# Shared expert tiles beside the routing steps of a mixture-of-experts FFN, and two small moves of work on VectorE in a two-layer decoder

### What does this kernel compute?

```python
x = x + L0_attn(layernorm(x))                # a: causal attention
x = x + L0_xattn(layernorm(x), ctx, ...)     # b: cross attention
x = x + L0_ffn(layernorm(x), ...)            # c: int8 activations, ternary weights
x = x + L1_attn(layernorm(x), ...)           # d: 16 heads, scores convolved over the heads
x = x + L1_xattn(ctx, layernorm(x), ...)     # e: latent attention
x = x + L1_ffn(layernorm(x), ...)            # f: mixture of experts

def L1_ffn(hidden, gate_w, w_gate, w_up, w_down, sw_gate, sw_up, sw_down):   # f; E=8, K=2, F=352
    x = hidden.reshape(-1, 256)
    scores = softmax(x @ gate_w.T)
    topk_w, topk_i = lax.top_k(scores, K)
    topk_w = topk_w / (topk_w.sum(-1, keepdims=True) + 1e-20) * 2.5
    combine = zeros((T, E)).at[arange(T)[:, None], topk_i].set(topk_w)
    g = silu(einsum('td,edf->etf', x, w_gate)) * einsum('td,edf->etf', x, w_up)
    y = einsum('te,etd->td', combine, einsum('etf,efd->etd', g, w_down))
    return y + (silu(x @ sw_gate) * (x @ sw_up)) @ sw_down    # two shared experts as one of width 704
```

### What was edited?

Three things change. In stage f the two blocks become one: the pipeline over the tiles begins right after the gate products, and the routing steps run inside it. VectorE picks experts at step 0, TensorE ranks the rows at step 2, VectorE works out the slots at step 2, the experts of the tiles at step 4 (was 0) and the weights at step 6 (was 2), and ScalarE's two exponentials stand at step 4 between its silus. The logits and the ranks now lie in PSUM bank 7, so the down products of the 32 A tiles share bank 6 alone. The scatters begin once the slots are there, and 16 rows of tiles go out for each 13 tiles through the up products (was 8 for 7). In stage c GpSimd instead of VectorE multiplies two scales. In stage d VectorE makes the low parts of three groups of queries between the moves of values, and those of the other five in units 0 to 4 of the main loop.

```diff
@@ stage c, last block
+                    g_eng.tensor_scalar(out2, inv2, gamma[1], 1.0, ALU.mult, ALU.mult).then_inc(out_ready.sem, 1)
...
-                    v.tensor_scalar(out2, inv2, gamma[1], None, ALU.mult).then_inc(out_ready.sem, 1)
@@ stage d, VectorE
-                for j in range(TB):
-                    queries_low(0, j)
                 for k in range(4):
+                    if k < 3:
+                        queries_low(0, k)
                     move_values(0, k, PS[:, k * BANK:(k + 1) * BANK])
 
                 for u in range(ALL + TAIL):
                     b, at = u // U, u % U
                     if u < ALL:
                         maximum(u)
+                    if u < TB - 3:
+                        queries_low(0, u + 3)
@@ stage f
-        CHOSEN, STEPS = 12, 38
+        CHOSEN, PLACED, STEPS = 12, 27, 38
...
         def y_bank(k):
-            return PS[:, (6 + k % 2) * BANK:(6 + k % 2) * BANK + D]
+            bank = 6 + (k % 2 if k > R0 else 0)
+            return PS[:, bank * BANK:bank * BANK + D]
@@ stage f, SyncE: one block, the transfers of the tiles behind those of the weights
+                    if s < R0:
+                        if s % TB == 0:
+                            sp.wait_ge(saved[s // TB].sem, saved[s // TB].at(16))
@@ stage f, GpSimd
                 split_low(g, 0)
...
                 g.wait_ge(rows_cleared.sem, rows_cleared.at(16 * 8))
+                g.wait_ge(route.sem, route.at(PLACED))
                 for t in range(NT):
-                    g.wait_ge(upped.sem, upped.at(7 * t // 8))
+                    g.wait_ge(upped.sem, upped.at(4 + 13 * t // 16))
                     for i in range(2):
                         g.indirect_dma_start(xs[:, :], bass.IndirectOffsetOnAxis(ap=slots[:, i, t:t + 1], axis=0),
                                              X[:, t, :], None).then_inc(spread.sem, 16)
@@ stage f, TensorE (the turns and gate products are now in banks 0 to 3 and 7, at the head of this block)
                 def down(k):
                     t.wait_ge(h_low.sem, h_low.at(k + 1))
-                    y_free(t, k - 2)
+                    y_free(t, k - 1 if k <= R0 else k - 2)
...
+                def rank_rows():
+                    t.wait_ge(const_built.sem, const_built.at(10))
+                    t.wait_ge(route.sem, route.at(CHOSEN))
+                    flat = chosen[:].rearrange("p t e -> p (t e)")
+                    t.matmul(PS[:, 7 * BANK:7 * BANK + (NT + 1) * E], before[:], flat, start=True, stop=False)
+                    for shift in range(1, NT + 1):
+                        last = t.matmul(PS[:, 7 * BANK + shift * E:7 * BANK + (NT + 1) * E], every[:],
+                                        flat[:, 0:(NT + 1 - shift) * E], start=False, stop=shift == NT)
+                    last.then_inc(ranked.sem, 1)
...
                 turn_x(0)
                 for i in range(K + 2):
                     if i + 1 < K:
                         turn_x(i + 1)
+                    if i == 2:
+                        rank_rows()
                     if i < K:
                         up(i)
@@ stage f, ScalarE
+                split_high(a, 0)
                 high_x(0)
                 for i in range(K + 3):
                     if i + 1 < K:
                         high_x(i + 1)
                     if is_routed(i - 3):
                         keep_y(i - 3)
+                    if i == 4:
+                        a.wait_ge(route.sem, route.at(2))
+                        a.activation(scores[:], shifted[:], ACT.Exp).then_inc(route_exp.sem, 1)
+                        a.wait_ge(route.sem, route.at(7))
+                        a.activation(second_exp[:], top[1][:], ACT.Exp).then_inc(route_exp.sem, 1)
@@ stage f, VectorE (pick_experts: the 12 steps up to chosen; place_rows: the 15 steps from rank to slots)
                     if i == 0:
+                        pick_experts()
+                    if i == 2:
+                        place_rows()
+                    if i == 4:
                         place_tiles(v, end)
-                    if i == 2:
+                    if i == 6:
                         weigh_picks(v)
```

More of the change, by code:

```diff
@@ L3353, in stage_expert_ffn, with g_bank, u_bank, y_bank @@
         end = ends[1][:, E // 2:E // 2 + E]
-        CHOSEN, STEPS = 12, 38
+        CHOSEN, PLACED, STEPS = 12, 27, 38
+        def g_bank(k):
+            return PS[:, (k % 2) * BANK:(k % 2) * BANK + F]
+        def u_bank(k):
+            return PS[:, (2 + k % 2) * BANK:(2 + k % 2) * BANK + F]
+        xT_bank = PS[:, 4 * BANK:4 * BANK + D]
+        hT_bank = PS[:, 5 * BANK:5 * BANK + 3 * P]
+        def y_bank(k):
+            bank = 6 + (k % 2 if k > R0 else 0)
+            return PS[:, bank * BANK:bank * BANK + D]
+        def is_routed(k):
+            return R0 <= k < B0
+        def y_free(eng, k):
+            if k >= B0:
+                eng.wait_ge(b_added.sem, b_added.at(k - B0 + 1))
+            elif k >= R0:
+                eng.wait_ge(y_kept.sem, y_kept.at(k - R0 + 1))
+            elif k >= 0:
+                eng.wait_ge(a_added.sem, a_added.at(k + 1))
+        gathered = [T[6], T[2], T[0], T[1]]
         with nc.Block() as block:
@@ L3364, in _ @@
                     load_net(sp, n)
+                for s in range(K + 3):
+                    k = s - 3
+                    if 0 <= k < R0:
+                        sp.wait_ge(a_added.sem, a_added.at(k + 1))
+                        sp.dma_start(rows(kept, k), T[k % 3][:]).then_inc(a_out[k % 3].sem, 16)
+                    if is_routed(k):
+                        r = k - R0
+                        sp.wait_ge(y_kept.sem, y_kept.at(r + 1))
+                        sp.dma_start(rows(ys, r), T[r % 2][:]).then_inc(y_out[r % 2].sem, 16)
+                    if B0 <= k < K:
+                        t = k - B0
+                        sp.wait_ge(b_added.sem, b_added.at(t + 1))
+                        sp.dma_start(rows(result, t), T[3 + t % 3][:]).then_inc(b_out[t % 3].sem, 16)
+                    if s < R0:
+                        if s % TB == 0:
+                            sp.wait_ge(saved[s // TB].sem, saved[s // TB].at(16))
+                        if s >= 3:
+                            sp.wait_ge(a_out[s % 3].sem, a_out[s % 3].at(16 * (s // 3)))
+                        sp.dma_start(T[s % 3][:], rows(kept, s)).then_inc(a_in[s % 3].sem, 16)
+                    if is_routed(s + 3):
+                        r = s + 3 - R0
+                        if r == 0:
+                            sp.wait_ge(spread.sem, spread.at(16 * 2 * NT))
+                        if r >= 3:
+                            sp.wait_ge(x_turned.sem, x_turned.at(s + 1))
+                        sp.dma_start(T[3 + r % 3][:], rows(xs, r)).then_inc(x_in[r % 3].sem, 16)
+                    if B0 <= s < K:
+                        t = s - B0
+                        if t >= 3:
+                            sp.wait_ge(b_out[t % 3].sem, b_out[t % 3].at(16 * (t // 3)))
+                        else:
+                            sp.wait_ge(x_turned.sem, x_turned.at(B0))
+                        sp.dma_start(T[3 + t % 3][:], rows(kept, t)).then_inc(b_in[t % 3].sem, 16)
+                    if s == R0 + 4:
+                        sp.wait_ge(downed.sem, downed.at(R0))
+                        load_net(sp, E + 1)
+                for i in range(3):
+                    sp.wait_ge(b_out[i].sem, b_out[i].at(16 * len(range(i, NT, 3))))
             @block.gpsimd
@@ L3393, in _ @@
                 split_low(g, 0)
[L3395 to L3500, removed]
-                step(v, v.tensor_tensor(first_tile[:], end, tiles[:], ALU.subtract))
-                step(v, v.tensor_scalar(first_row[:], first_tile[:], float(P), None, ALU.mult))
-                step(v, v.tensor_tensor(place_all[:], rank[:, 0:NT, :], per_expert(first_row[:]), ALU.add))
-                for i in range(2):
-                    step(v, v.tensor_tensor(cell[:], pick[i][:], place_all[:], ALU.mult))
-                    step(v, v.tensor_reduce(slot_f[i][:], cell[:], AXIS.X, ALU.add))
-                    step(v, v.tensor_copy(slots[:, i, :], slot_f[i][:]))
@@ L3509, in g_bank @@
-        def g_bank(k):
-            return PS[:, (k % 2) * BANK:(k % 2) * BANK + F]
-        def u_bank(k):
-            return PS[:, (2 + k % 2) * BANK:(2 + k % 2) * BANK + F]
-        xT_bank = PS[:, 4 * BANK:4 * BANK + D]
-        hT_bank = PS[:, 5 * BANK:5 * BANK + 3 * P]
-        def y_bank(k):
-            return PS[:, (6 + k % 2) * BANK:(6 + k % 2) * BANK + D]
-        def is_routed(k):
-            return R0 <= k < B0
-        def y_free(eng, k):
-            if k >= B0:
-                eng.wait_ge(b_added.sem, b_added.at(k - B0 + 1))
-            elif k >= R0:
-                eng.wait_ge(y_kept.sem, y_kept.at(k - R0 + 1))
-            elif k >= 0:
-                eng.wait_ge(a_added.sem, a_added.at(k + 1))
@@ L3533, in stage_expert_ffn @@
-        gathered = [T[6], T[2], T[0], T[1]]
```

(132 more changed lines are left out.)

### What did one profiled run look like?

The page is one execution under the profiler, slowest core; times in us unless marked ns, Lnnn a source line. Parts: engine busy times, 40 slices in busy tenths (PEclk is TensorE's granted clock), DMA queues, the critical chain, the costliest instruction groups (busy, mean ns, idle before and its releaser), DMA issues. The chain is left out here.

```text
span 4029.0 us, 64280 instructions
## 1 busy us (share of the span) xinstructions
PE 3486.7 (87%) x22159; PEld 2789.4 (69%) x22159; DVE 2943.1 (73%) x5980; ACT 2558.7 (64%) x3386; POOL 1824.3 (45%) x1127
## 2 busy tenths in 40 slices
PE   6867623469999999999999999995889899699999
PEld 4645421247777777877777778884667667699999
DVE  4568789868878887788878888884767666464447
ACT  2334445648778887788878888882667666244433
POOL 0034410026655565565555656551767676360005
PEclk9988856689999999999999999996999999699999
DMA  1057700058878887787878878882559468643224
GB/s 49 0 100 131 142 1 1 1 144 147 144 138 148 141 144 140 139 153 137 146 138 141 153 140 153 154 155 54 99 90 172 84 123 139 192 142 96 75 79 145
DMA packets 1571361, 470.22 MB, mean 117 GB/s; under 512 B 1507175, under 2 KB 1565160, under 8 KB 1569768
## 3 DMA queue, kind: packets, MB, share of 16 engines
q1 hardware_dynamic: 1564903, 449.40, 58.8%
q0 software_dynamic: 6144, 16.79, 1.3%
HBM read 49.00 MB, written 39.58 MB: 22 GB/s over the span
## 5 line engine op out<-in xcount | busy, mean ns | idle before, releaser
L2320 DVE TENSOR_REDUCE d_neg_max<-psum 128x1 f32<-128x1024 f32 x512 | 625.0, 1221 | 251.1 <-PE psum L2061 245.4
L2210 ACT ACTIVATE psum<-psum,d_bias 128x1024 f32<-128x1024 f32 x512 | 557.5, 1089 | 341.6 <-DVE d_bias L2324 338.0
L2061 PE MATMUL psum<-d_KH,d_QH 128*128 128x512 f32 x2048 | 683.1, 415 | 24.0 <-DVE d_halves L2329 16.7
L2329 DVE SCALAR_TENSOR_TENSOR d_halves<-psum,d_halves 128x1024 f16<-128x1024 f32 x512 | 623.0, 1217 | 24.7 <-ACT d_halves L2217 21.8
L2061 PE MATMUL psum<-d_KL,d_QH 128*128 128x512 f32 x2048 | 638.2, 393 | 0.0
L2061 PE MATMUL psum<-d_KH,d_QL 128*128 128x512 f32 x2048 | 637.3, 393 | 0.0
L2020 POOL TENSOR_TENSOR d_KC<-d_KC,d_tap_of 128x1024 f32<-128x1024 f32 x126 | 301.7, 2394 | 570.5 <-ACT d_tap_of L2200 570.5
L2217 ACT ACTIVATE d_halves<-psum 128x1024 f16<-128x1024 f32 x512 | 521.2, 1018 | 3.5
L2061 PEld LDWEIGHTS psum<-d_KH,d_QH 128*128 128x128 f32 x2048 | 361.0, 189 | 136.3 <-issue 40.6
L2061 PEld LDWEIGHTS psum<-d_KH,d_QL 128*128 128x128 f32 x2048 | 385.4, 188 | 86.6
L2061 PEld LDWEIGHTS psum<-d_KL,d_QH 128*128 128x128 f32 x2048 | 385.3, 188 | 86.6
(11 more groups left out here) (514 smaller groups left out, 7485.0 us busy)
## 6 DMA issues: line engine op xcount, KB each, us to landing
f_weights_raw<-in_L_ffn_packed_dram SPq DMA_DIRECT2D x10, 1088.0 KB, 15.3
f_tile<-expert_rows SPq DMA_DIRECT2D x71, 128.0 KB, 2.2
f_expert_out<-f_tile SPq DMA_DIRECT2D x71, 128.0 KB, 1.7
d_probsT<-d_halves SPq DMA_TRANSPOSE x512, 4.3
f_tile<-f_kept_rows SPq DMA_DIRECT2D x64, 128.0 KB
expert_rows<-d_group_mixT SPq DMA_DIRECT2D x7, 1024.0 KB, 11.4
residual_stream<-in_x_dram SPq DMA_DIRECT2D x4, 1024.0 KB, 9.5
f_kept_rows<-residual_stream SPq DMA_DIRECT2D x4, 1024.0 KB, 8.8
```

Of the source, the lines that this page charges most:

```text
L2061: last = t.matmul(scores_at(u)[:, cols], q_part[:, ch, j * P:(j + 1) * P], k_part[hh % 2][:, ch, cols], start=k == 0, stop=k == 5)
L2210: a.activation(scores_at(u), scores_at(u), ACT.Exp, bias=bias[u % 2][:, 0:1])\
L2320: v.tensor_reduce(neg_max[u % 2][:], scores_at(u), AXIS.X, ALU.max, negate=True)\
L2329: v.scalar_tensor_tensor(halves[u % 4][:, 1, :], scores_at(u), LIFT, halves[u % 4][:, 0, :], ALU.mult, ALU.subtract).then_inc(probs_low.se ...
```

### How long did it take before?

| what | value |
|---|---|
| time, median of 3 runs (lowest to highest) | 4029.07 us (4023.95 to 4038.36) |
| the profiled execution's own time | 4030.78 us |
| its span in the profile | 4029.0 us |
| TensorE busy (matmul) | 3486.7 us, 87% |
| VectorE busy | 2943.1 us, 73% |
| ScalarE busy | 2558.7 us, 64% |
| GpSimd busy | 1824.3 us, 45% |
| mean granted TensorE clock | 0.932 of full speed |

### What happened to the run time?

The kernel needs nearly the same time, 0.28% less.

| what | before | after |
|---|---|---|
| time, median of 10 runs each (lowest to highest) | 4032.17 us (4019.26 to 4038.36) | 4019.41 us (4012.84 to 4025.72) |
| ratio after to before, 95% interval | | 0.9972 [0.9962, 0.9982] |
| span of the profiled execution | 4029.0 us | 4015.4 us |
| busy: TensorE, VectorE, ScalarE, GpSimd | 3486.7, 2943.1, 2558.7, 1824.3 us | 3489.2, 2936.8, 2563.5, 1828.4 us |
| mean granted TensorE clock | 0.932 | 0.936 |

The kernel became faster by 11.3 us (0.28% of 4032.17), with an interval of 7.3 to 15.3 us.

A forecast was written before the change was run, and what follows sets the result against it. The prediction took TensorE, held up by a serial chain at f's head, to bound the kernel. Gains of 6 us in f and 4.5 in d, none in c, gave 10.5 us, so 4018.5 us, range 4009 to 4028 us.

The forecast's parts named there:

- that of f: Stage f: 15.7 us of TensorE's waiting go and part comes back, leaving a gain of about 6 us.
- d's 4.5 us: Stage d: five of eight low parts leave the path TensorE waits on, counted as a gain of 4.5 us.
- c's nothing: Stage c: the scale product is worth some tenths of a us at most, and none was counted.
- 15.7 of the 18.70 us of waiting: Head of f: first up product starts some 3 us after the gate products, so about 15.7 us of waiting go.
- 9.75 come back: Stage f: the part of the saved waiting given back, as 3.75 us of ranking, 3 of stalls and another 3.
- 3.75 for ranking: Stage f: the 3.75 us of ranking stay on TensorE's queue, now among the tiles.
- 3 for stalls behind VectorE's routing steps: Stage f: VectorE's routing steps delay its own products and low parts, stalling TensorE, counted as 3 us.
- 3 for table loads and the moved helpers: Stage f: two more ScalarE table loads of 1.28 us and two routing helpers at steps 4 and 6 cost 3 us.
- 7.33 x 5/8 = 4.6 us: Head of d: five of eight low parts, 7.33 us in all, leave the path TensorE waits on, 4.6 us.
- fit later into VectorE's waits on scores: Stage d: the five moved low parts fit into VectorE's later waits on scores; 4.5 us gain counted.
- The strongest way to a slower time: Stage f: single down-product bank costs TensorE 0.6 us per A tile, 19 us, giving 4038 us; slower by over 0.3%: 0.08.

### Why the time came out as forecast, with one term missed and one given back

The kernel is 11.3 us faster (0.9972, interval 0.9962 to 0.9982), and 10.5 us were forecast. The sum was right by luck: of its three terms that of f held, d's 4.5 us were 0.5, and c's nothing was 5.5, and the errors of the last two all but cancel.

**The main cause** is two things of nearly the same size. In f the routing steps, which TensorE waited for, run beside the tiles of the shared expert: 5.4 us by the traces (499.4 and 502.0 us with it, 503.1 to 509.1 without). In c the late start of GpSimd's first arithmetic has moved from the head of d, where VectorE waited 9.58 us for it, into c, where VectorE waits 3.00 us (and 2.28 are left at the head of d): 5.5 us over the mean of the traces. The third part, in d, where five of eight low parts of queries moved from the head of the stage into its first units, is worth 0.5. Each part alone in the kernel before measured 0.9991 [0.9979, 1.0002] (f), 0.9984 [0.9971, 0.9996] (c) and 0.9999 [0.9987, 1.0011] (d); the three differences from 1 add up to 0.26%, and the whole change measured 0.28%. Of the three, only c's is clear of noise by its own time; f's share rests on the traces.

**f: 6 us forecast, 5.4 read from the traces.** The steps were that 15.7 of the 18.70 us of waiting at the head go, and that 9.75 come back: 3.75 for ranking, 3 for stalls behind VectorE's routing steps, 3 for table loads and the moved helpers. The head held: the first up product starts 2.68 us after the gate products, and at the first silu the lead is 15.1 us. In all 9.7 us come back, but not where they were put: less near the head, and some later, where none were forecast. The ranks took 2.05 us and not 3.75, since the granted clock over them is now 1.00 (2.4 GHz) instead of 0.50 (1.2 GHz), and by the fifth tile 5.4 us were gone, with the two table loads of 1.28 us in them as forecast. Between the 21st and the 32nd shared tile another 3.5 us went, more in the trace of the change (5.2) than in that of f's part alone (2.0). There TensorE stood idle 4.1 and 2.5 us, against 0.6 to 1.5 in the five traces without f's part. Of that, 1.1 and 1.2 us stand ahead of down products, which share one PSUM bank. In the trace of the change TensorE waited 1.66 us at one place, and behind it the granted clock was 0.58 for 4 us; with f's part alone it was 1.00 throughout. With two banks from the sixth tile on, the waits ahead of down products are all but gone, others are longer, and that kernel measured 0.9971 [0.9957, 0.9984], the same as the change as it is. Why the other waits grow is open.

**d: 4.5 us forecast, 0.5 measured.** Two steps failed. The first is the size of what leaves the head, 7.33 x 5/8 = 4.6 us: TensorE's wait ahead of the scores fell by 2.7 us only, from 6.40 to 3.68, as the three low parts that stayed took 1.99, 0.67 and 2.10 us beside GpSimd's work, 4.8 of the 7.33. That the lead at unit 0 was 4.6 us all the same is luck: the first maximum came 3.1 us behind the first scores (4.4 in one of three traces) instead of 5.5, because the granted clock of the first scores was 1.00 (0.72 in that one) and not 0.51 to 0.55. The second step that failed is that five low parts "fit later into VectorE's waits on scores": behind unit 0 VectorE sets the pace. In the first units it was already busy 19.07 of 20.45 us, and with the low parts 24.07 of 24.55. There were waits of 1.4 us for work that was put at 4.6 us by its time at the head; in the trace of the change the five low parts took 0.41, 2.17, 1.15, 0.41 and 1.86 us, 6.0 in all, the long ones beside GpSimd's work. All but 0.5 us of the lead was gone by unit 8. The idle share of VectorE in that very stretch, a line of the windows, would have told this beforehand.

**c: nothing forecast, 5.5 us measured.** The term that is missing. The forecast costed the product of two scales by its length, some tenths of a us, and did not look at what the engine that takes it over does next. Behind the all-reduce over the partitions in c, the first arithmetic of GpSimd starts 7.0 to 7.8 us behind a pair of instructions in its queue that change its configuration (MODIFY_POOL_CONFIG), be it the product of the scales, a spare product or the layernorm's first operation; memsets ahead of the pair don't have it. Before, that was the layernorm's at the head of d, which started 7.50 us behind its operands; once another operation had gone first, it started 0.19 us behind them. So 7.3 us are gained there, and c's last block gives back 1.4 to 3.4, as VectorE now waits for the product in it. A spare product that nobody reads, in the kernel before, gave 0.9971 [0.9960, 0.9982], without any change for VectorE: this shows that the gain lies in the late start's place. The Trainium skill ("GPSIMD Engine Reference", section "Instruction dispatch") says that a first call to a kernel that is freshly loaded pays an instruction load of about 6 us, which leaves no instruction of its own in the profile. The trace agrees in that the wait follows the change of configuration and stands under no instruction, at 7.0 to 7.8 us; that it is such a load was not shown by a run.

**The strongest way to a slower time** was that the single bank costs 0.6 us in each of the 32 shared tiles, 19 us. The 0.6 us came from no row. That slower time did not come: TensorE's waits ahead of the down products of these tiles add up to 2.7 us (2.3 with f's part alone, none without it), and the lead of f at the 32nd tile is still 6.1 us.

**What a comparison of two single traces would have said wrongly.** The profiled spans differ by 13.6 us. Of these, 6.7 us are three places in d at which VectorE took 2.63 instead of 0.40 us in the one execution and not in the other; 4.1 us the other way lie ahead of c's last block, in code that is the same in both (its first product starts at 768.3 us before and at 772.4 after). Over the seven traces of kernels that have these places, five of them with parts of the change, the slow ones numbered 3, 0, 1, 0, 2, 0 and 2, without regard to which parts were in. With the normalizing moved by one unit in the kernel before, the time was 0.9981 [0.9969, 0.9993], so they cost time, but no trace shows that the change takes them away.

### What carries over to other kernels?

Before an operation is moved to another engine, look at the idle time with no releaser ahead of that engine's next operations, and for a change of configuration in its queue: a start-up wait like GpSimd's here stands before whichever comes first, and an operation that does nothing, put where nobody waits, can take it off the path. Work that is moved out of a head "into the waits" of a loop needs the windows of that loop's first units: VectorE was busy 93% there, and gave the lead back. And when parts of a change are smaller than 0.3%, measure each alone and read each in several traces by stretches between common events; the sum of a forecast can be right with its terms wrong.

### What did the hardware show that was not expected?

- GpSimd's late start: behind a partition all-reduce, the next arithmetic starts 7.0 to 7.8 us behind a pair of MODIFY_POOL_CONFIG in all eight traces, whether it stands in c or at the head of d. Such a pair doesn't always cost it: in the trace of before one stands at 21.92 us, and the arithmetic behind it starts at 22.03.
- VectorE and GpSimd at the same time on SBUF: of two operations that start 0.09 us apart, VectorE's took 0.40 us in one execution and 2.63 in another, until GpSimd's was through (983.58 + 2.63 = 986.21 against 983.67 + 2.39 = 986.06). The Trainium skill ("SBUF — State Buffer", section "SBUF: two separate sides") says that the ports which GpSimd shares with VectorE, in its modes that use two ports, are a lock, and that whichever starts first has it for its whole instruction. The trace agrees that the loser waits about as long as the other works; that the first to start wins is not seen in the recorded starts, since VectorE's was first both times.
- TensorE's clock at the head of d. Before, TensorE had been idle for 6.40 us and the first 6 us of scores had a granted clock of 0.54, mostly the lower level (1.2 GHz), at 1.05 us for two matmuls; after, it had been idle for 3.68 us, and the first 6 us were granted 1.00 (2.4 GHz), at 0.62 us. With the change and two banks in f it had been idle for 3.67 us too, and they were granted 0.72. So the lead at unit 0 was larger than the earlier start of the scores, by 2.5 us in the trace of the change.
